# Five engine programs emitted without a block around them, in a cross-attention kernel on eight cores

### What does this kernel compute?

```python
Q = jnp.einsum('bqd,de->bqe', text_embeds, Wq) + bq
K = jnp.einsum('bkd,de->bke', step_embeds, Wk) + bk
V = jnp.einsum('bkd,de->bke', step_embeds, Wv) + bv
scores = jnp.einsum('bqe,bke->bqk', Q, K)
attn = jax.nn.softmax(scores, axis=-1)
out = jnp.einsum('bqk,bke->bqe', attn, V)
return out + text_embeds
```

### What was edited?

The block is no longer opened. Each of the five functions gets a name, takes its engine as an argument, and is called once at the end, so that its instructions are emitted directly into the kernel. Leaving the block had emitted a branch, a drain and semaphore events by which all engines meet; none is emitted now. The bodies of the programs are unchanged, the last wait of the sync program for its stores among them.

```diff
-        block = ctx.enter_context(nc.Block())
-
-        @block.sync
-        def _(sp):
+        def sync_program(sp):
...
-        @block.gpsimd
-        def _(pool):
+        def gpsimd_program(pool):
...
-        @block.scalar
-        def _(act):
+        def scalar_program(act):
...
-        @block.vector
-        def _(dve):
+        def vector_program(dve):
...
-        @block.tensor
-        def _(pe):
+        def tensor_program(pe):
...
+        sync_program(nc.sync)
+        gpsimd_program(nc.gpsimd)
+        scalar_program(nc.scalar)
+        vector_program(nc.vector)
+        tensor_program(nc.tensor)
+
```

### Where does the old version spend its time?

One profiled execution on the slowest core, in us unless ns is written; L12 is line 12 of the kernel. 1 busy time (PEld: TensorE's weight loads), 2 busy tenths in 40 slices (PEclk: granted clock), 3 DMA queues, 4 the chain that ended last, 5 costly groups with the idle time before them and its releaser, 6 DMA issues.

```text
span 53.5 us, 774 instructions; the slowest of 8 cores (52.2 to 53.5 us)
## 1 busy us (share of the span) xinstructions
PE 49.8 (93%) x272; PEld 43.2 (81%) x272; DVE 36.6 (68%) x59; ACT 28.4 (53%) x51; POOL 17.8 (33%) x18
## 2 busy tenths in 40 slices
PE   4999999999999999999999999999999999999800
PEld 3799786788888888888889888899999999888600
DVE  0300925729789819957999999999900969995820
ACT  4500405087649289529699995835819594400000
POOL 4100000000000000079999292366998098000000
PEclk9999999999999999999999999999999999999999
DMA  0499999989998988798300000000000000005582
GB/s 0 95 316 202 172 264 267 321 231 359 325 285 285 359 313 161 144 354 334 126 9 0 0 0 0 6 0 0 0 12 0 0 0 0 0 0 193 199 313 79
DMA packets 2579, 7.65 MB, mean 143 GB/s; under 512 B 400, under 2 KB 656, under 8 KB 2448
## 3 DMA queue, kind: packets, MB, share of 16 engines
q1 hardware_dynamic: 2576, 7.61, 48.5%
HBM read 6.56 MB, written 1.05 MB: 142 GB/s over the span
## 4 chain that ended last, share of the span: by engine, by line
PE 93%; DVE 1%; issue 0%; DVEq 0%
PE bank L476 19%; PE bank L485 7%; PE bank L421 7%; PE bank L420 7%; PE bank L419 7%; PE bank L441 7%; PE bank L430 7%; PE bank L444 5%; PE bank L447 5%; PE bank L463 5%; PE bank L459 5%; PE bank L462 5%; PE bank L487 4%; PE bank L427 3%; PE bank L495 2%; DVE out_rows L412 1%
## 5 line engine op out<-in xcount | busy, mean ns | idle before, releaser
L296 DVE TENSOR_TENSOR xq_lo<-xq_raw,xq_hi 128x512 fp32r<-128x512 f32 (+2 forms) x14 | 11.6, 859 | 1.4 <-ACT xq_hi L204 1.3
L204 ACT CAST xq_hi<-xq_raw 128x512 fp32r<-128x512 f32 (+2 forms) x14 | 8.1, 621 | 7.4 <-DMA xq_raw<-in_xT_Wq_dram 7.4
L169 POOL TENSOR_TENSOR xq_raw<-xq_raw,ck_raw 128x512 f32<-128x512 f32 x1 | 1.3, 1297 | 21.5 <-DVE xq_raw L331 21.5
L296 DVE TENSOR_TENSOR ck_lo<-ck_raw,ck_hi 128x1024 fp32r<-128x1024 f32 x4 | 4.9, 1224 | 1.9 <-ACT ck_hi L204 1.9
L485 PE MATMUL bank<-k_both,q_hi 128*128 128x512 f32 x16 | 5.7, 398 | 0.0
L204 ACT CAST ck_hi<-ck_raw 128x1024 fp32r<-128x1024 f32 x4 | 4.2, 1056 | 2.6 <-DMA ck_raw<-in_cT_Wk_dram 2.6
L462 PE MATMUL bank<-ck_lo,ck_hi 128*128 128x512 f32 x12 | 4.7, 389 | 0.0
L463 PE MATMUL bank<-ck_hi,ck_lo 128*128 128x512 f32 x12 | 4.7, 389 | 0.0
L487 PE MATMUL bank<-k_both,q_lo 128*128 128x256 f32 x16 | 4.5, 281 | 0.0
L310 DVE CAST xq_hi<-xq_raw 128x384 fp32r<-128x384 f32 (+1 forms) x4 | 1.0, 290 | 5.0 <-DMA xq_raw<-in_xT_Wq_dram 5.0
L175 POOL TENSOR_TENSOR x_bv<-x_rows,bv_rows 128x512 f32<-128x512 f32 x3 | 4.3, 1438 | 0.0
(11 more groups left out here) (90 smaller groups left out, 128.7 us busy)
## 6 DMA issues: line engine op xcount, KB each, us to landing
xq_raw<-in_xT_Wq_dram SPq DMA_DIRECT2D x4, 512.0 KB, 8.2
ck_raw<-in_cT_Wk_dram SPq DMA_DIRECT2D x4, 512.0 KB, 12.5
wv_raw<-in_Wv_dram SPq DMA_DIRECT2D x1, 1024.0 KB, 17.3
x_rows<-in_x_dram SPq DMA_DIRECT2D x1, 1024.0 KB, 19.4
out_dram<-out_rows SPq DMA_DIRECT2D x3, 256.0 KB, 2.5
bv_rows<-in_bv_dram SPq DMA_DIRECT2D x1, 256.0 KB, 17.5
out_dram<-out_rows SPq DMA_DIRECT2D x2, 128.0 KB, 2.1
bqk_col<-in_bqk_dram SPq DMA_DIRECT2D x1, 4.0 KB, 9.2
```

The costliest lines, as they stand in the source:

```text
L204: nc.scalar.copy(hi, raw).then_inc(done, 1)
L296: nc.vector.tensor_tensor(lo, raw, hi.bitcast(F32), ALU.subtract).then_inc(done, 1)
```

### What were the times without the change?

| what | value |
|---|---|
| median of 3 runs | 55.36 us (55.17 to 55.88) |
| the profiled execution's own time | 55.3 us |
| its span, slowest core (core 7) | 53.5 us |
| spans of the 8 cores | 52.2 to 53.5 us |
| TensorE (matmul) busy | 49.8 us, 93% |
| VectorE busy | 36.6 us, 68% |
| ScalarE busy | 28.4 us, 53% |
| GpSimd busy | 17.8 us, 33% |
| TensorE's granted clock, core 7 | 1.000 |
| the chain that ended last | PE 93%, DVE 1%, issue 0% |

### What was expected?

The prediction took TensorE to bound the kernel, its chain of waits giving it 93% of the span, unchanged. Only the closing meeting's tail came off: 55.36 - 0.35 = 55.0 us, between 54.5 and 55.4 us.

### Did it help?

New time over old: 0.9881, so faster.

The changed kernel took 54.86 us (54.52 to 55.00, six runs), the kernel before 55.38 us (55.17 to 55.88, six runs): ratio 0.9881, interval 0.9841 to 0.9922.

The account below looks back on a forecast made before the run.

Parts of the forecast that it names:

- What stood behind the landed stores: Tail from SyncE's branch out at 53.1 us to the span's end at 53.5: 0.4 us removed, perhaps 0.05 us staying.
- The drains of the other engines: Four engines' drains, beginning from 42.7 to 50.7 us beside TensorE's work or the stores: removing them gives nothing.
- The branch into the block: At the front, between ScalarE's wait until 0.73 us and the first load at 0.74 us: costs at most 0.05 us.
- The way to a slower time: Code laid out anew, instructions fetched later in the first microseconds, first loads slip: 55.7 us; chance 0.03 of over 2% slower.
- What lies outside the span: 1.8 us of launch and end; early engines finishing their part beside the stores might give up to another 0.5 us.
- the low end: Lower bound of the predicted time, 54.5 us, set by the possible further gain in launch and end.

### Why was the prediction right?

The main cause is the meeting of all engines at the end, which leaving the block had emitted. With the meeting alone put back and no branches, the kernel stood at 0.997 of the kernel before; with the branches alone put back and no meeting it stood at 0.991, where the changed kernel itself stood at 0.988 and 0.990. The measured gain, 55.38 - 54.86 = 0.52 us, has two parts of nearly equal size: one in the span, one outside of it. A smaller share of it, about 0.1 us, goes with the branches out of the block.

- **What stood behind the landed stores, forecast at 0.35 us net and put down to the meeting.** Right in size. SyncE reached the end of its program at 53.1 us in a span of 53.5 us, and after the change the span ends with the wait for the stores. From the end of the last store's issue to the end of the span a core took 1.92 us in the median before and 1.59 us after, 0.33 us less; from the landing of the last store to the end of the span every core took 388 ns before and 34 ns after. Not all of it was the meeting's: with the meeting put back without the branches it was 293 ns. So the meeting's steps are 259 ns, and 95 ns go with SyncE's branch out of the block. SyncE's next instruction started 0.12 us after that branch had ended; with the meeting alone it started 0.04 us after the plain wait that stands there instead.
- **The drains of the other engines, forecast to cost nothing.** Right for their own time: GpSimd's 2.6 us drain began at 42.7 us, 8 us before the last store was issued, and ran beside other work.
- **The branch into the block, forecast at 0.05 us at most.** Right: the first load is issued at 0.74 us with and without the branches. The way to a slower time, a later fetch of the first instructions, did not come about either. The branch out got no price of its own in the forecast. It is worth the 95 ns above; with both branches put back and no meeting the span kept 15 of them (49 against 34 ns behind the landing), and 1.67 us lay outside the span against 1.55. The intervals of the two ratios, 0.9873 to 0.9945 with the branches and 0.9866 to 0.9939 without, are too wide to show a cost of this size in the time itself. The Trainium skill's page "Runtime: NRT & Kernel Launch" says in "Instruction fetch mechanics" that a taken branch can stall the fetch when its target isn't in the window already held; these traces show no such stall at the start. What fills the 0.12 us behind the branch out they do not show.
- **What lies outside the span, forecast at nothing in the sum and up to 0.5 us at the low end.** This is the term that was mis-sized: it gave about 0.27 us. The time less the slowest span is 1.82 us in the kernel before and 1.55 in the changed one. The cause was named rightly, a part of the end that early engines can do beside the stores, but it belonged in the sum. With it the sum would have been about 55.36 - 0.35 - 0.27 = 54.7 us. The forecast of 55.0 us was 0.14 us above the measured 54.86 us, and the low end of the range, 54.5 us, had room for this term.

What decides the part outside was not in the prediction. With GpSimd alone made to wait for the landed stores at its end, 2.08 us lay outside; with TensorE alone 1.80; with ScalarE and VectorE 1.68; with all four 2.01; with SyncE alone, as in the changed kernel, 1.55. So what lies outside depends on which engine ends late, and a late GpSimd costs most, 0.3 to 0.5 us more than a late TensorE, ScalarE with VectorE, or SyncE. How many engines are late does not add up. The change lets GpSimd, which is done some 8 us early, go ahead to its end beside the output stores; the meeting had held it until almost the last moment.

What the runs leave open is how this comes about. Either each engine has an end of its own behind its last instruction, GpSimd's being the longest, and the latest sets the time; or one end is handed on through the engines in a fixed order, with GpSimd early in it. Neither reading, with a fixed length for GpSimd, gives the time of the meeting. GpSimd leaves it 0.09 us before the end of the span, so 2.08 - 0.09 = 1.99 us should lie outside, and 1.82 us did (1.83 us with the meeting alone). TensorE leaves it last, and the 1.80 us with a late TensorE alone would fit; then GpSimd's end after a meeting is at least 0.17 us shorter than after a wait for the stores, and why is not known.

The Trainium skill's page "Runtime: NRT & Kernel Launch" lists, in "The ~15µs preamble/postamble breakdown", a wait until all engines are done and a reset of 51 semaphores per engine behind a kernel. Both readings fit with that; what these ends consist of, no run here shows.

### What carries over to other kernels?

When every engine's work is already ordered by semaphores and one engine waits for the stores, a closing meeting is pure tail: here 0.26 us in the span and about 0.27 us behind it. With the branch out of the block, another 0.1 us, it was what a 55 us kernel could shed, 1.0 to 1.2% of its time. In a short kernel, look at which engine must be the last to finish: one wait at the end of GpSimd's program cost as much outside the span as holding all engines. Read such a change from the stretch behind the last store and from the time less the span, not from the difference of two slowest spans, which moved by only 0.1 us here.

### What did the runs show that was not expected?

- The time outside the span is not a constant of the launch: 1.55 to 2.08 us with the same work inside, depending mainly on which engines ended late.
- A meeting of engines that have long drained costs 0.26 us of span. With three in a row the second took 0.33 us and the third 0.65 us: in the third ScalarE began its drain only 0.38 us after leaving the second. An average over both would have hidden this.
- SyncE's branch out of the block, a recorded instruction of 33 ns, is worth 95 ns of span, because the next instruction starts 0.12 us after it.
- An engine's drain can look large and be free: GpSimd's took 2.65 us ahead of the first meeting and 34 to 41 ns in the two behind it.
